# Gated cross-attention with FFN: a second batch's context turned by VectorE, and the weights' grid moved to VectorE

**Profiler page.** How to read it: one execution, slowest core, us unless ns; L and a number is a source line. 1 busy time by engine, 2 the same in 40 slices (tenths; PEclk the granted TensorE clock), 3 DMA queues, 4 the chain that set the end, 5 groups by cost and what they waited for, 6 DMA issues and landing times.

```text
span 128.4 us, 2510 instructions
## 1 busy us (share of the span) xinstructions
PE 120.5 (94%) x846; PEld 103.4 (81%) x846; DVE 92.7 (72%) x209; ACT 90.6 (71%) x142; POOL 86.9 (68%) x68
## 2 busy tenths in 40 slices
PE   6969999999998999999999999999997999999970
PEld 4748879989987998988999798999895984446850
DVE  2174899998999966993999954682864947777650
ACT  3199998999399999419799782597935839765000
POOL 3259642899579999999993999996599508800000
PEclk9999999999999999999999999999999999999999
DMA  3996299979991999267400330073000000000055
GB/s 77 378 307 176 80 397 302 163 114 158 354 358 63 176 169 147 54 205 256 162 5 0 65 121 0 5 224 105 0 0 5 3 0 0 0 0 0 0 165 167
DMA packets 33924, 15.93 MB, mean 124 GB/s; under 512 B 25716, under 2 KB 32632, under 8 KB 33912
## 3 DMA queue, kind: packets, MB, share of 16 engines
q1 hardware_dynamic: 33912, 15.77, 46.2%
HBM read 14.72 MB, written 1.05 MB: 123 GB/s over the span
## 4 chain that ended last, share of the span: by engine, by line
PE 66%; DVE 19%; ACT 9%; issue 3%; DVEq 0%; ACTq 0%
PE pv L755 16%; PE pv L759 8%; PE ring L724 7%; PE scores L779 7%; PE ring L795 5%; PE scores L737 5%; PE scores L741 5%; PE scores L742 5%; PE pv L801 4%; DVE sp L617 3%; DVE pT_lo L599 3%; DVE cr L607 3%; DVE wg L645 2%; ACT bias L506 2%; DVE cTl_a L599 2%
## 5 line engine op out<-in xcount | busy, mean ns | idle before, releaser
L599 DVE TENSOR_TENSOR pT_lo<-ring,pT_hi 128x512 fp32r<-128x512 f32 (+1 forms) x32 | 18.2, 582 | 8.2 <-ACT pT_hi L480 8.2
L480 ACT ACTIVATE pT_hi<-ring 128x512 fp32r<-128x512 f32 (+1 forms) x32 | 15.5, 507 | 11.4 <-PE ring L724 7.8
L422 POOL TENSOR_TENSOR chl_a<-cn,chl_a 128x1024 fp32r<-128x1024 f32 x8 | 19.2, 2399 | 6.4 <-ACT chl_a L495 6.4
L755 PE MATMUL pv<-chl_a,pT_hi 128*128 128x256 f32 x128 | 18.5, 287 | 0.6 <-DVE xs L640 0.6
L617 DVE CUSTOM_DVE_ANT_0 sp<-scores,bias 128x1024 f32<-128x1024 f32 (+1 forms) x16 | 15.7, 983 | 2.9 <-PE scores L742 1.8
L755 PEld LDWEIGHTS pv<-chl_a,pT_hi 128*128 128x128 f32 x128 | 16.4, 189 | 1.1 <-DVE xs L640 0.8
L422 POOL TENSOR_TENSOR chl_b<-cn,chl_b 128x1024 fp32r<-128x1024 f32 (+1 forms) x8 | 13.1, 1637 | 5.2 <-ACT chl_b L495 4.8
L724 PE MATMUL ring<-ident,sp 128*128 128x128 f32 (+1 forms) x104 | 15.7, 273 | 0.8 <-DVE pT_lo L599 0.8
L515 ACT ACTIVATE sp<-sp,nb,sc 128x1601 f32<-128x1601 f32 x8 | 13.8, 1725 | 1.6 <-DVE nb L624 1.6
L436 POOL TENSOR_TENSOR ws<-ws,wg 128x1024 f32<-128x1024 f32 x6 | 14.3, 2386 | 0.6 <-DVE wg L645 0.6
L437 POOL TENSOR_TENSOR wq<-ws,wg 128x1024 bf16<-128x1024 f32 x6 | 14.3, 2386 | 0.5
(11 more groups left out here) (78 smaller groups left out, 277.7 us busy)
## 6 DMA issues: line engine op xcount, KB each, us to landing
cn<-in_ctx_dram SPq DMA_DIRECT2D x12, 512.0 KB, 5.3
cb<-in_ctx_dram SPq DMA_DIRECT2D x16, 192.0 KB, 4.2
ws<-in_L_ffn_w_gating_dram SPq DMA_DIRECT2D x4, 512.0 KB, 5.4
ws<-in_L_ffn_w_linear_dram SPq DMA_DIRECT2D x2, 512.0 KB, 3.8
out_dram<-xs SPq DMA_DIRECT2D x8, 128.0 KB, 1.8
mrow<-in_mask_BxS_bk_dram SPq DMA_DIRECT2D x4, 200.1 KB, 5.8
xs<-in_x_dram SPq DMA_DIRECT2D x1, 512.0 KB, 6.3
cn<-in_ctx_dram SPq DMA_DIRECT2D x4, 65.0 KB
```

The source lines that it names most:

```text
L422: nc.gpsimd.tensor_tensor(chl(b, g)[0:parts, :, D:2 * D], cn[0:parts, t0:t1, :], chl(b, g)[0:parts, :, 0:D].bitcast(f32), ALU.subtract).th ...
L480: nc.scalar.activation(dst, bank_view(f, size), ACT.Copy, scale=-FOLD if f[0] == "X" else 1.0).then_inc(hi_ready, 1)
L599: nc.vector.tensor_tensor(dst, bank_view(f, size), hi.bitcast(f32), ALU.subtract).then_inc(freed, 1)
L755: nc.tensor.matmul(pv[:, 0:D], pT_hi[0:parts, t, :], ctx[0:parts, t - t0, D * part:D * (part + 1)], start=(t == 0 and part == 0), stop=False)
```

**Old kernel.**

| what | value |
|---|---|
| time, median of 3 runs | 129.25 us (128.34 to 129.93) |
| the profiled execution's own time | 130.21 us |
| its span | 128.4 us |
| TensorE (PE) busy, as modelled | 120.5 us, 94% |
| VectorE (DVE) busy | 92.7 us, 72% |
| ScalarE (ACT) busy | 90.6 us, 71% |
| GpSimd (POOL) busy | 86.9 us, 68% |
| POOL, both passes of the weights' rounding (L436, L437) | 14.3 + 14.3 us |
| the chain that ended last, by engine | PE 66%, DVE 19%, ACT 9%, issue 3% |
| DMA | 15.93 MB in 33924 packets, of these 25716 under 512 B |

**Computes.**

```python
x = x + tanh(g_xattn[0]) * xattn(layernorm(x), ctx_2048, mask)      # (4, 256, 256)
x = x + tanh(g_ffn[0]) * ffn(layernorm(x), w_gating, w_linear)

def xattn(h, ctx, mask):              # ctx (4, 1601, 256), mask (4, 1601)
    scores = einsum('bsd,bmd->bsm', h, ctx) / sqrt(256)
    scores = where(mask[:, None, :], scores, -1e30)
    return einsum('bsm,bmd->bsd', softmax(scores), ctx)   # 0 where a batch has no valid key

def ffn(x, w_gating, w_linear):       # operands rounded to float8 e4m3, hidden size 1024
    return qdot(gelu(qdot(x, w_gating[0])) * qdot(x, w_gating[1]), w_linear)
```

**Change tried.** Batch 1 joins batches 2 and 3 in `BLOCKED`: its six full ctx transposes on TensorE and the splits behind them go, and three turns of VectorE come. The blocks' DMA now comes by groups of 512 keys, four transfers each, with runs of 64 floats instead of 32 in the source; the features of a partition are then interleaved (d k), and x and the tail follow that order by strided reads. The weights' grid, one pass on VectorE and two on GpSimd before, becomes two passes on VectorE. The gates come as one row by ScalarE's queue, and a matmul with ones spreads them; there are 15 warm-up matmuls in place of 22. The step that turns the row maximum into the exponential's bias is apart from the mask step (P). All five orders of work are new.

```diff
-    WARM = 22
+    WARM = 15
-    BLOCKED = (2, 3)
+    BLOCKED = (1, 2, 3)
     SP_ORDER = steps("""
-        x0 c0:0 x1 c0:2 c0:3 c0:1 m0 m1 x2 c1:0 g x3 c1:2 c1:1 w0 c1:3 b2 w1 c2:0 m3 c2:1 w2 m2 b3 c2:3 w3 c2:2
...
+        c0:2 x0 c0:1 c0:0 c0:3 m0 x1 x2 b1:0 b1:1 x3 c1:3 b1:2 m1 m2 c1:1 b2:0 b2:1 c1:0 b2:2 w0 c1:2 m3
...
     DVE_ORDER = steps("""
-        G0 X0 G1 C0:1 C0:0 C0:6 C0:4 C0:5 C0:3 X1 C0:2 G2 M0:0 M0:1 G3 C1:0 C1:1 X2 M1:0 T0:1 T0:0 C1:3 G4 C1:2
-        W0 C1:4 C1:5 M1:1 O0 T0:2 M2:0 T0:3 C1:6 D2:0 D2:1 M2:1 W1 T1:0 T1:1 D2:2 A0 T1:3 O1 X3 M3:0 U0 T1:2
...
+        G0 C0:5 C0:4 X0 C0:3 C0:2 C0:1 C0:6 C0:0 G1 G2 M0:0 X1 D1:0 M0:1 P0 M1:0 D1:1 X2 T0:2 M1:1 P1 T0:0
+        G3 T0:1 D1:2 T0:3 C1:6 M2:0 O0 T1:2 G4 A0 T1:3 D2:0 U0 M2:1 T1:1 P2 D2:1 M3:0 T1:0 O2 M3:1 O1 X4 P3
+        X3 T2:1 A1 D2:2 T2:0 T2:2 W0 M4:0 T2:3 C2:6 D3:0 M4:1 T3:0 U1 P4 W1 T3:2 A2 O4 T3:1 T3:3 D3:1 M5:0
+        O3 D3:2 M5:1 T4:1 A3 P5 T4:0 T4:3 W2 U2 M6:0 T4:2 U3 W3 C3:6 T5:2 T5:1 M6:1 A4 P6 O5 T5:0 U4 M7:0
...
-            def load_blocks(b):
-                earlier = [dve_d[s] for s in turns if s[1] < b]
-                if earlier:
-                    sp_eng.wait_ge(turned, max(earlier))
-                src = ctx_2048[b, 0:NF * P, :].rearrange("(m q) (k i d) -> k i q m d", q=Q, k=KD, d=Q)
-                for k in range(KD):
-                    for i in range(P // Q):
-                        sp_eng.dma_start(cb[Q * i:Q * (i + 1), k, :, :], src[k, i]).then_inc(b_in, 16)
+            def load_blocks(b, g):
+                if b - 1 in BLOCKED:
+                    sp_eng.wait_ge(turned, dve_d[("D", b - 1, g)])
+                src = ctx_2048[b, GT * P * g:GT * P * (g + 1), :].rearrange("(m q) (i e) -> i q m e", q=Q, e=KD * Q)
+                for i in range(P // Q):
+                    dst = cb[Q * i:Q * (i + 1), GT * GT * g:GT * GT * (g + 1), :, :].rearrange("p m d k -> p m (d k)")
+                    sp_eng.dma_start(dst, src[i]).then_inc(b_in[g], 16)
...
-                actor.wait_ge(g_in, 32)
-                nc.scalar.activation(tg[:], graw[:], ACT.Tanh).then_inc(tg_ready, 1)
+                actor.wait_ge(g_spread, 1)
+                nc.scalar.activation(tg[:], pv[:, 0:2], ACT.Tanh).then_inc(tg_ready, 1)
...
-            def round_w(i):
-                pool.wait_ge(wg_ready, dve_w[("W", i)])
-                link(nc.gpsimd.tensor_tensor(ws[:, i % 2, :], ws[:, i % 2, :], wg[:, :], ALU.add))
-                nc.gpsimd.tensor_tensor(wq[:, i, :], ws[:, i % 2, :], wg[:, :], ALU.subtract).then_inc(w_ready, 1)
...
             def w_grid(i):
                 dve.wait_ge(abs_ready, act_w[("W", i)])
-                nc.vector.tensor_scalar(wg[:, :], wg[:, :], GRID_MIN * 2.0 ** 20, None, ALU.max).then_inc(wg_ready, 1)
+                w = ws[:, i % 2, :]
+                nc.vector.scalar_tensor_tensor(out=w, in0=wg[:, :], scalar=GRID_MIN * 2.0 ** 20, in1=w,
+                                               op0=ALU.max, op1=ALU.subtract).then_inc(w_far, 1)
+                dve.wait_ge(w_far, dve_w[("W", i)])
+                nc.vector.scalar_tensor_tensor(out=wq[:, i, :], in0=wg[:, :], scalar=GRID_MIN * 2.0 ** 20, in1=w,
+                                               op0=ALU.max, op1=ALU.subtract).then_inc(w_ready, 1)
...
             for _ in range(WARM):
                 nc.tensor.matmul(pv[:, 0:BANK // 2], warm[:, 0:P], warm[:, :], start=True, stop=True)
+            pe.wait_ge(ones_ready, 1)
+            pe.wait_ge(g_in, 32)
+            nc.tensor.matmul(pv[:, 0:2], ones[:, :], graw[:, :], start=True, stop=True).then_inc(g_spread, 1)
```

More of the change, by code:

```diff
@@ L76, in gated_cross_attention_ffn @@
     SP_ORDER = steps("""
-        x0 c0:0 x1 c0:2 c0:3 c0:1 m0 m1 x2 c1:0 g x3 c1:2 c1:1 w0 c1:3 b2 w1 c2:0 m3 c2:1 w2 m2 b3 c2:3 w3 c2:2
-        c3:1 w4 c3:3 c3:0 w5 c3:2 o3 o1 o2 o4 o5 o0 o6 o7""")
+        c0:2 x0 c0:1 c0:0 c0:3 m0 x1 x2 b1:0 b1:1 x3 c1:3 b1:2 m1 m2 c1:1 b2:0 b2:1 c1:0 b2:2 w0 c1:2 m3
+        c2:3 b3:0 w1 b3:2 c2:0 b3:1 w2 c2:1 c2:2 c3:0 w3 c3:1 c3:3 w4 c3:2 w5 o2 o3 o1 o0 o5 o4 o6 o7""")
     ACT_ORDER = steps("""
-        K0 X0 R0:0 C0:1 C0:0 K1 R0:2 C0:6 C0:4 C0:5 R0:1 X1 C0:3 C0:2 B0 K2 R0:3 C1:1 X2 C1:0 E0 R1:1 T0:1 T0:0
@@ L81, in gated_cross_attention_ffn @@
[L81 to L85, removed]
-    DVE_ORDER = steps("""
-        G0 X0 G1 C0:1 C0:0 C0:6 C0:4 C0:5 C0:3 X1 C0:2 G2 M0:0 M0:1 G3 C1:0 C1:1 X2 M1:0 T0:1 T0:0 C1:3 G4 C1:2
-        W0 C1:4 C1:5 M1:1 O0 T0:2 M2:0 T0:3 C1:6 D2:0 D2:1 M2:1 W1 T1:0 T1:1 D2:2 A0 T1:3 O1 X3 M3:0 U0 T1:2
[L89 to L92, removed]
+        R0:2 K0 C0:5 C0:4 X0 R0:1 C0:3 C0:2 R0:0 C0:1 C0:6 C0:0 B0 K1 R0:3 X1 K2 D1:0 J E0 X2 T0:2 D1:1 T0:0
@@ new lines, in gated_cross_attention_ffn @@
+        T0:1 E1 T0:3 C1:6 B1 D1:2 T1:2 T1:3 R1:1 B2 K4 R1:3 T1:1 K3 D2:0 T1:0 E2 D2:1 X3 X4 T2:1 W0 R1:0
+        T2:0 T2:2 T2:3 D2:2 E3 R1:2 C2:6 T3:0 B3 W1 D3:0 E4 T3:2 T3:1 L0 T3:3 R2:0 D3:1 T4:3 W2 R2:1 T4:1
+        T4:0 D3:2 R2:2 R2:3 L1 E5 T4:2 W3 N0 C3:6 T5:2 R3:1 T5:1 L3 L2 N1 T5:0 E6 T5:3 R3:2 T6:2 W4 R3:0 E7
+        T6:1 R3:3 T6:0 W5 T6:3 H0 T7:3 T7:0 H1 T7:2 T7:1 L4 H2 L5 L6 H3 N2 H4 L7 H5 H6 N3 H7 H8 H9 H10 H11
+        H12 H13 H14 H15""")
+    DVE_ORDER = steps("""
+        G0 C0:5 C0:4 X0 C0:3 C0:2 C0:1 C0:6 C0:0 G1 G2 M0:0 X1 D1:0 M0:1 P0 M1:0 D1:1 X2 T0:2 M1:1 P1 T0:0
+        G3 T0:1 D1:2 T0:3 C1:6 M2:0 O0 T1:2 G4 A0 T1:3 D2:0 U0 M2:1 T1:1 P2 D2:1 M3:0 T1:0 O2 M3:1 O1 X4 P3
+        X3 T2:1 A1 D2:2 T2:0 T2:2 W0 M4:0 T2:3 C2:6 D3:0 M4:1 T3:0 U1 P4 W1 T3:2 A2 O4 T3:1 T3:3 D3:1 M5:0
+        O3 D3:2 M5:1 T4:1 A3 P5 T4:0 T4:3 W2 U2 M6:0 T4:2 U3 W3 C3:6 T5:2 T5:1 M6:1 A4 P6 O5 T5:0 U4 M7:0
+        T5:3 T6:2 M7:1 P7 W4 O6 A5 T6:0 T6:1 O7 T6:3 W5 T7:3 H0 U5 A6 T7:2 T7:0 U6 H1 H2 T7:1 A7 U7 H3 H4 H5
+        H6 H7 H8 H9 H10 H11 H12 H13 H14 Y0 H15 Y1 Y2 Y3 Y4 Y5 Y6 Y7""")
@@ L93, in gated_cross_attention_ffn @@
     POOL_ORDER = steps("""
-        F0 Z0:0 Z0:2 Z0:1 Z0:3 F1 Z1:1 Z1:0 F2 F3 I0 D2:0 I1 D2:2 D2:1 Q0 Z2:1 Z1:3 Z1:2 I2 D3:0 Z2:0 D3:1 Q1 Q2
-        Z2:3 Z2:2 D3:2 Q3 F4 I3 Z3:1 Q4 Z3:0 Z3:3 Z3:2 Q5 I4 Q6 Q7 I5""")
+        Z0:2 F0 Z0:1 Z0:0 Z0:3 F2 D1:0 F1 D1:1 D1:2 F3 Z1:3 Q0 Z1:1 D2:0 D2:1 Z1:0 D2:2 Z1:2 D3:0 Q1 Z2:0
+        D3:1 Z2:1 F4 Z2:3 Z2:2 D3:2 Q3 Q2 Z3:2 Z3:0 Z3:3 Q4 Z3:1 Q6 Q5 Q7""")
     PE_ORDER = steps("""
-        X0 C0:1 C0:0 C0:4 C0:6 C0:5 S0:0 X1 C0:3 C0:2 S0:3 S0:2 S0:1 C1:1 C1:0 X2 S1:0 S1:1 S1:3 T0:1 T0:0 C1:3
@@ L98, in gated_cross_attention_ffn @@
[L98 to L102, removed]
@@ L103, in gated_cross_attention_ffn @@
-        H11 H12 H13 H14 H15 Y0 Y1 Y2 Y3 Y4 Y5 Y6 Y7""")
+        C0:5 C0:4 X0 C0:3 C0:2 C0:1 C0:0 C0:6 S0:1 S0:0 S0:3 X1 S0:2 S1:1 S1:0 S1:3 X2 S1:2 T0:2 T0:0 S2:0
+        T0:1 T0:3 V0:2 C1:6 S2:1 V0:1 T1:3 V0:3 T1:2 V0:0 S3:0 T1:1 S2:3 V1:3 T1:0 S2:2 X4 S3:1 S3:2 V1:2
+        S3:3 X3 V1:1 T2:1 V1:0 S4:1 T2:0 T2:2 T2:3 S4:0 V2:1 C2:6 V2:0 T3:0 S4:2 S4:3 V2:3 T3:2 T3:3 S5:1
+        V2:2 S5:2 T3:1 S5:0 T4:1 V3:1 V3:3 T4:3 S5:3 V3:0 T4:0 V3:2 S6:0 V4:0 S6:1 T4:2 N0 V4:1 T5:2 V4:2
+        C3:6 T5:1 S6:2 S7:0 S6:3 V4:3 N1 T5:0 S7:1 V5:2 T6:2 T5:3 S7:2 S7:3 V5:1 T6:1 T6:0 V5:3 V5:0 H0 T6:3
@@ L105, in counted @@
+        H1 V6:2 T7:3 T7:2 V6:0 T7:0 V6:3 V6:1 T7:1 H2 V7:2 V7:0 V7:3 V7:1 N2 H3 H4 H5 H6 N3 H7 H8 H9 H10 H11
+        H12 H13 H14 H15 Y0 Y1 Y2 Y3 Y4 Y5 Y6 Y7""")
     def counted(order, letters):
@@ L115, in gated_cross_attention_ffn @@
     dve_m, dve_o, dve_a, dve_u = (counted(DVE_ORDER, c) for c in "MOAU")
-    dve_nb = {s: n + 1 for n, s in enumerate(s for s in DVE_ORDER if s[0] == "M" and s[2] == 1)}
+    dve_p = counted(DVE_ORDER, "P")
     dve_w, dve_h, dve_y = (counted(DVE_ORDER, c) for c in "WHY")
     act_b = counted(ACT_ORDER, "B")
-    pool_z, pool_d, pool_i, pool_f, pool_q = (counted(POOL_ORDER, c) for c in "ZDIFQ")
+    pool_z, pool_d, pool_f, pool_q = (counted(POOL_ORDER, c) for c in "ZDFQ")
     fills = [s for s in PE_ORDER if s[0] in "XCTN"]
@@ L130, in masked_by, with weighing @@
         return max(dve_m[("M", j, h)] for h in range(2))
+    def weighing(j):
+        return [s[2] for s in PE_ORDER if s[0] == "V" and s[1] == j]
     def turned_by(j):
@@ L145, in gated_cross_attention_ffn @@
         cn = sb("cn", [P, NT, D], f32)
-        cb = sb("cb", [P, KD, NF * GT, Q], f32)
+        cb = sb("cb", [P, NF * GT, Q, KD], f32)
         cr = sb("cr", [P, 2, KD, BANK], f32)
@@ L181, in gated_cross_attention_ffn @@
         neg = sb("neg", [P, 1], f32)
-        graw = sb("graw", [P, 2], f32)
+        eps = sb("eps", [P, QT], f32)
+        graw = sb("graw", [1, 2], f32)
+        ones = sb("ones", [1, P], f32)
         tg = sb("tg", [P, 2], f32)
@@ L210, in gated_cross_attention_ffn @@
         c_in = [sem(f"c_in{g}") for g in range(NG)]
-        b_in = sem("b_in")
+        b_in = [sem(f"b_in{g}") for g in range(NG - 1)]
         m_in = [sem("m_in0"), sem("m_in1")]
@@ L219, in gated_cross_attention_ffn @@
         dve_link = sem("dve_link")
+        ones_ready = sem("ones_ready")
+        g_spread = sem("g_spread")
```

(64 more changed lines are left out.)

**Estimate beforehand.** Bound by warm-up matmuls and ScalarE's first splits up to 16 us, VectorE from 17.36 to 41.2 us, then TensorE to the end. 129.25 - 2.6 - 0.7 + 0.5 = 126.4 us, range 123.5 to 129.6.

**Effect.** The edit cost 1.9% of the run time.

The kernel became slower: 132.0 us (median of 4 runs, 131.43 to 132.18) against 129.59 us before; the ratio is 1.0193, with an interval of 1.0109 to 1.0276. Ratios here compare only executions of the faster of two states that the kernels run in, so they differ a little from the quotient of the medians. The profiled execution took 132.18 us, its span is 130.4 us.

What follows compares the result with a forecast made beforehand.

Steps and rivals of the forecast that it cites:

- batch 1's transposes: 24 ctx transposes leave TensorE; with VectorE's relief of about 2.7 us counted once as the same path time: -2.6 us.
- the shorter start: At the start, seven fewer warm-up matmuls are 1.55 us, but first transposes wait for the first ctx group: -0.7 us.
- The eight transposes: TensorE transposes taken from the profile before at 0.87 us for eight, to price batch 1's 24 at about 2.6 us.
- The stretch that VectorE bounded: Second stage of the chain of waits, 17.36 to 41.2 us, almost wholly VectorE; to be relieved by about 2.7 us.
- the price given back: 0.5 us added for the two-pass weight grid on VectorE, all behind 45 us, where little slack is left.
- the grid's six added passes: Second VectorE pass of each weight step, over 128x1024; all grid passes 14.0 us instead of 7.0, costing 0.5 us.
- the unit price: 1164 ns for each VectorE grid pass, estimated from the old one-pass row.
- GpSimd's work as nothing: The weights' 28.6 us leaving GpSimd count nothing, as GpSimd ended no long wait of the chain.
- The way to the other side: Two-pass grids fill VectorE from 45 to 100 us, TensorE waits for probability splits; 4 to 5 us back, about 131 us.

**Why the prediction was wrong.**

**The main cause.** The weights' grid, moved to VectorE as passes with two SBUF operands, and GpSimd's subtractions, which also work in SBUF, exclude each other: in the trace, whichever starts second stands still until the first has ended. The twelve passes took 21.8 us; with GpSimd's subtractions for batches 2 and 3 cut to 32 columns they take 14.8. GpSimd's instructions stretched as well (71.9 us busy, against 63.9 when the passes were replaced). With transposes in place of the passes (16.5 us in all, the weights left at zero) and GpSimd's work whole, the kernel took 125.0 us, not 132.0, and from 50 to 101 us the chain of waits was TensorE's alone. So the collisions cost about 6 to 7 us: 7.0 by the medians, 5.9 by the ratios to the kernel before ((1.0193 - 0.9737) times 129.59). Whether the time that VectorE lost or the time that GpSimd lost weighed more was not separated.

**The gain came out near the forecast's size, which checks the sum and not its terms.** The prediction took 2.6 us off for batch 1's transposes and 0.7 us for the shorter start, 3.3 us in all. (The eight transposes whose row it priced by turn probabilities, not ctx; both kinds have a mean of 273 ns.) With the grid's collisions away (the transposes in place) the kernel ran at 0.9737 of the time before, 3.4 us less (1 - 0.9737, times 128.67); with GpSimd's subtractions cut instead it ran at 0.9662, 4.4 us less. The stretch that VectorE bounded did go: from 7.4 to 45.6 us the changed kernel's chain is TensorE's, where VectorE had held it from 17.36 to 41.2 us. But the loads, all five orders and GpSimd's share changed in the same step, and which part of the gain is which was not tested; that the sum fits may be luck.

**The step that failed is the price given back.** The prediction counted 0.5 us for the grid's six added passes; they gave back about 6 to 7. It put the twelve passes at 14.0 us, and they took 21.8. Its first fault is how it read the unit price. It took 1164 ns from the mean of the old one-pass grid. That mean hid two prices. The old step's durations (ns: min/median/max), and its longest one with GpSimd's instruction at that time:

```profile
L645 DVE TENSOR_SCALAR wg<-wg x6: 680/972/2052, 27.3 to 102.6; 128x1024 f32<-128x1024 f32 x6
...
36.43 2.05 DVE L645 TENSOR_SCALAR wg<-wg 128x1024 f32<-128x1024 f32 x1
...
35.52 2.41 POOL L430 TENSOR_TENSOR cTl_a<-cr,cTh_a 128x1024 fp32r<-128x1024 f32 x1 [1.72 <-ACT cTh_a L485]
```

The old pass, too, took 0.68 us alone; the one that began at 36.43 ended at 38.48, 0.55 us after GpSimd's subtraction (35.52 + 2.41 = 37.93). So the collision stood in the trace of before, behind a mean: 680 against 2052 ns for the same shape. That 1164 ns is close to the 1.22 us that a new pass takes undisturbed is luck: it averages free and waiting passes of another form, with one SBUF operand.

**The second fault was to count GpSimd's work as nothing because it ended no long wait.** The chain follows semaphores. A collision has none: in these traces it is shown as busy time of the engine that stands still. What it was worth to take 28.6 us of rounding off GpSimd was not measured by itself, but GpSimd's remaining subtractions set how long the new passes last. With those of batches 2 and 3 cut to 32 columns, the passes, whole, took 14.8 us and the kernel 125.1 us.

**The way to the other side was named, with the wrong mechanism.** The prediction gave 131 us for the case in which the passes fill VectorE from 45 to 100 us; that lies outside its range, and the case got no chance of its own. VectorE was indeed busy for 48.27 of the 51 us from 50 to 101 us and TensorE idle for 5.2. But VectorE's fullness was not the cause: it was busy for 46.81 us with the transposes in place, and TensorE then did 391 matmuls there in place of 337, without a pause.

The Trainium skill, "SBUF — State Buffer", section "Who interferes with whom", says that only the port pair shared by VectorE and GpSimd causes contention, and that it is an exclusive lock. The trace agrees: with the passes cut to 32 columns, one took 2.33 us and ended 0.05 us after GpSimd's instruction; with GpSimd's subtractions cut as well such a pass took 0.19 us. The Trainium skill, "GPSIMD Engine Reference", section "Key points", names the VectorE instructions concerned as those in a 2-port mode or with two SBUF inputs. The trace agrees on two inputs: the two-operand passes took up to 3.28 us, the transposes with one operand 1.23 us beside the same subtractions. But one operand is no guard by itself: the old grid's pass has one and took 2.05 us beside a subtraction in place of 0.68. Whether it ran in a 2-port mode no run here shows.

**What did not cause it.** In the profiled execution TensorE's granted clock fell at the start. Two one-microsecond stretches of it:

```profile
6.00:7.00 1.00, 0.44 (x2) 0.20 (x2) 0.35 (x1) 1.00 (x4) 1.00 (x1) 1.00 0.99 366
...
8.00:9.00 1.00, 1.00 (x7) 1.00 (x6) 0.27 (x1) 0.77 (x2) 0.91 (x4) 0.50 0.89 266
```

After the gap around 6 us, in which TensorE was busy for 0.44 of a microsecond, the clock went to the lower of its two levels, 1.2 GHz (0.50). But the same kernel's executions with a mean clock of 0.999 or 1.0 took 131.43 to 132.0 us, and up to 50 us the kernel was ahead of the old one all the same.

**What to carry to other kernels.**

Before work goes from GpSimd to VectorE, look at what GpSimd keeps. Here a VectorE pass over two SBUF tensors took 1.2 us alone and up to 3.3 us when a GpSimd instruction was under way, and it held GpSimd up in turn; the old pass over one SBUF tensor waited too. Take an instruction's shortest and longest time from the trace, not its mean; where they differ threefold for one shape, find out who was running at the time. To keep such a move's gain, two ways suggest themselves: forms whose time the trace shows unchanged beside GpSimd (here the transposes, and the splits that read PSUM, at most 0.69 us for 512 columns), or stretches in which GpSimd rests. No run tried either with the grid's own arithmetic.

**What the runs showed of the hardware.**

In these traces the exclusion goes by who is first, and for whole instructions: a pass of 32 columns waited 2.1 us behind a subtraction of 1024 columns, while a subtraction that began during a pass took 2.85 us (2.21 with the transposes in its place). An f32 pass over 1024 columns in one SBUF tensor took 0.68 us alone and one over two SBUF tensors 1.22 us, so the move nearly doubled even the undisturbed price of each pass. The profile counts all of this as busy time, so a busy VectorE is not always one at work.
